# Padding blocks of two expert mixtures issued half by ACT, and the loads of experts 4 to 7 moved from POOL to the sync engine's queue

## The chip, the cores and the metric

The kernel runs on one core of one Trainium2 chip. The metric is device time in microseconds (us) of one execution; three runs of the kernel before gave 2494.53, 2498.32 and 2499.14 us, median 2498.32 us. The engines are named as in the profile: PE (TensorE, with PEld for its weight loads), DVE (VectorE), ACT (ScalarE), POOL (GpSimd) and SP (the sync engine, which only issues DMAs). A small q behind a name (SPq, ACTq) marks an instruction of the engine's own sequencer: a DMA issue, a register load, a wait.

## The reference, cut to what matters

`x` has 4096 tokens of 256 values. Four blocks run one behind the other, each with a residual:

```
x = x + four transformer layers(layernorm(x))           # the function attention() of the kernel
x = x + L0_ffn(layernorm(x))                            # 8 experts, 256 -> 256, best of 8 per token
x = x + L1_attn(layernorm(x))                           # a gated unit, token by token here
x = x + L1_ffn(layernorm(x))                            # 8 experts, 256 -> 1024 -> 256, best of 8
```

Both mixtures send each token to one expert, the one with the highest router probability, and scale what it gives by that probability:

```
idx  = argmax(softmax(xt @ Wr + br));  gate = max(softmax(...))
y[t] = gate[t] * (relu(xn[t] @ W1[idx[t]] + b1[idx[t]]) @ W2[idx[t]] + b2[idx[t]])     # second mixture
```

## The kernel before, in words

`attention()` takes the four layers and is not touched. `tail()` holds the rest, in these stages.

**Router of the first mixture** (lines 1263 to 1283 on ACT, 1440 to 1447 on POOL, 1646 to 1661 on DVE). Eight chunks of 512 tokens; POOL scatters each token's row with an indirect DMA (line 1432) into a DRAM array `order1`, in which every expert has a region of 4224 rows. The function `tables(0)` on DVE (line 1610 on) turns the counts into three small tables: `fill_i`, the row at which each expert's tokens end; `row_i` and `owner_i`, the first row and the expert of each of 39 slots of 128 rows.

**Padding blocks.** The last slot of an expert is seldom full, so 128 rows of a constant are written behind each expert's tokens, eight blocks for the eight experts: function `fill` on SP (lines 1016 to 1021). It waits for the tables (line 1019), and for each expert loads a row number into a register (line 1020) and issues one DMA from DRAM to DRAM (line 1021): 130 KB a block for `order1`, 257 KB for `order2` of the second mixture. SP then waits for all eight, and for all scatters, before it fetches the first slot.

**The long middle stage** (lines 1177 to 1210 on PE, 1312 to 1368 on ACT, 1495 to 1506 on POOL, 1712 to 1746 on DVE). Ten chunks of four slots run through the first mixture's experts, the gated unit and the router of the second mixture, all in a software pipeline whose order is written out by hand. SP fetches a slot's rows at line 1030, 39 times, each after the slot four earlier has been used. POOL scatters the results to `order2` (line 1504, by line 1432).

**Weights of the second mixture.** Each expert has two matrices of 1 MB, loaded by `load` (lines 976 and 977) to its own part of `w_all`, which lies on memory that earlier stages give up one after the other. Experts 0 to 3 lie on what is free by then and are loaded by SP between the fetches of slots 8, 12, 16 and 20 (lines 1031 to 1035). Experts 4 to 7 lie on `su`, `sv`, `rt_hi`, `rt_lo`, `rt_c`, `ew`, `eb` and the small tables, and are loaded by POOL, behind the last of its scatters: it waits for the last users of that memory (lines 1508 to 1512; for expert 7 the tables too), and issues each load once the one before has landed (line 1517). `w_in` counts the loads up, 32 for an expert. SP loads the bias `b2` (line 1037) when PE has ended its last matrix product of the gated unit.

**Second mixture** (from line 1215 on PE, 1372 on ACT, 1520 on POOL, 1749 on DVE). After the second tables come the eight padding blocks of `order2`; then SP waits for all scatters and blocks (lines 1053 to 1055), and the 39 slots run one after the other: PE multiplies the transposed rows by `W1` (line 1230), turns the next slot's rows (1238), multiplies by `W2` (1244) and turns the hidden rows (1251). It waits for `w_in` of the slot's expert (line 1226); experts come in ascending order. SP fetches the rows of slot n + 1 (line 1047, after the transposes of slot n - 1) and the rest of slot n (line 1051). POOL sends the results out (line 1527).

Of the kernel before, what the change touches and what calls it, by code (L numbers as in the profile page):

```python
# [11 lines left out]
P = 128  # L12
# [14 lines left out]
NX = 8  # L27
# [5 lines left out]
SLOTS = NT + NX - 1  # L33
NCH = (SLOTS + CT - 1) // CT
REGION = S + P
# [787 lines left out]
def tail(nc, d, out, x, w_all, ident, bank):  # L823

    with ExitStack() as ctx:
# [94 lines left out]
        def ints(name, p, *shape):  # L920
# [7 lines left out]
        fill_i = [ints(f"fill_i{i}", 1, NX) for i in range(2)]  # L928
# [3 lines left out]
            tables fill_1 fill_2 in1_a in1_b in1_c in1_d rows_0 xs0_pe xs0_act y0_pe y0_dve l0_dve  # L932
            moments_b small_b rows_b ahead turned_b hi_b lo_b u_pe u_act prod o_pe o_dve ob_done uv_hi uv_lo uv_in
            moments_c small_c rows_c turned_c evac_c logits_c expd_c picked_c ranks_c part_c dest_c sent_c0 sent_c1 sent_c2
            pool2 held2 held3 w_late w_in b2_in n_in0 n_in1 r_in0 r_in1
            xs_pe xs_act hr_pe hr_dve ht_pe ht_act y_pe y_dve out0 out1""".split()
        s = {n: ctx.enter_context(nc.semaphore("f_" + n)) for n in names}
        x_in = d["L0_attn_x"].rearrange("b (c t p) e -> p (b c) t e", p=P, t=CT)
        out_rows = out.rearrange("b s e -> (b s) e")
        order1 = nc.dram_tensor("order1", [NX * REGION + P, PAY1], F32).ap()  # L940
        order2 = nc.dram_tensor("order2", [NX * REGION + P, PAY], F32).ap()
# [32 lines left out]
        def load(eng, e, done):  # L974

            eng.dma_start(w1[:, e, :, :], d["L1_ffn_W1"][e].rearrange("(k p) f -> p k f", p=P)).then_inc(s[done], 16)
            eng.dma_start(w2[:, e, :, :], d["L1_ffn_W2"][e].rearrange("(k p) f -> p k f", p=P)).then_inc(s[done], 16)

        @block.sync
        def _(sp):  # L980
            def small_in(to, what, done):
                sp.dma_start(to, what, allow_slow_non_contiguous=True).then_inc(s[done], 16)

            for c in range(3):
                sp.dma_start(x0[:, c], x_in[:, c]).then_inc(x0_in[c], 16)
            for i, (w, b) in enumerate((("L0_ffn_router_w", "L0_ffn_router_b"), ("L1_ffn_Wr", "L1_ffn_br"))):
                small_in(rw[:, i, :, :], d[w].rearrange("(k p) n -> p k n", p=P), "rw_in")
                small_in(rb[:, i, :], d[b].partition_broadcast(P), "rw_in")
            small_in(prio[:, :], d["c_prio"].partition_broadcast(P), "rw_in")
            small_in(region[:, :], d["c_region"].partition_broadcast(P), "consts_in")  # L990
            small_in(slot_no[:, :], d["c_slot"].partition_broadcast(P), "consts_in")
            small_in(token[:, :], d["c_token"], "consts_in")
            small_in(low[:, :], d["c_low"], "consts_in")
            for c in range(3, NC):
                sp.wait_ge(s["added"], c - 2)
                sp.dma_start(x0[:, c % 3], x_in[:, c]).then_inc(x0_in[c % 3], 16)
            sp.dma_start(order1[NX * REGION:NX * REGION + P, :], d["c_fill1"]).then_inc(s["trash_in"], 16)
            sp.dma_start(order2[NX * REGION:NX * REGION + P, :], d["c_fill2"]).then_inc(s["trash_in"], 16)
            for k in range(EH):
                sp.dma_start(ew_x[:, k], d["L0_ffn_expert_w"][:, k * P:(k + 1) * P, :].rearrange("x p n -> p x n")).then_inc(s["ew_in"], 16)  # L1000
            sp.dma_start(eb[:, :, :].rearrange("p x n -> p (x n)"),
                         d["L0_ffn_expert_b"].rearrange("x n -> (x n)").partition_broadcast(P)).then_inc(s["eb_in"], 16)
            for i, name in enumerate(("L1_attn_u_w", "L1_attn_v_w")):
                sp.dma_start(uv_whole[:, i], d[name].rearrange("(k p) n -> p k n", p=P)).then_inc(s["uv_in"], 16)
            sp.dma_start(ow[:, :, :], d["L1_attn_o_w"].rearrange("(k p) n -> p k n", p=P)).then_inc(s["at_in"], 16)
            for to, name in ((ub, "L1_attn_u_b"), (vb, "L1_attn_v_b")):
                small_in(to[:, :], d[name].rearrange("(k p) -> p k", p=P), "at_in")
            heads = d["L1_attn_t_zero"].rearrange("(m h) o -> h (m o)", h=2)
            for h in range(2):
                small_in(tz[64 * h:64 * h + 64, :], heads[h].partition_broadcast(64), "at_in")  # L1010
            sp.dma_start(ob[:, :], d["L1_attn_o_b"].partition_broadcast(P)).then_inc(s["at_in"], 16)
            for i, name in enumerate(("L1_ffn_ln_g", "L1_ffn_ln_b")):
                small_in(lng[:, i, :], d[name].rearrange("(k p) -> p k", p=P), "e2_in")
            small_in(b1[:, :, :], d["L1_ffn_b1"].rearrange("x (f p) -> p x f", p=P), "e2_in")

            def fill(i, to, what, done):

                sp.wait_ge(s["tables"], i + 1)
                for e in range(NX):
                    r = sp.value_load(fill_i[i][0:1, e:e + 1], min_val=0, max_val=NX * REGION - P)  # L1020
                    sp.dma_start(to[bass.ds(r, P), :], d[what]).then_inc(s[done], 16)

            fill(0, order1, "c_fill1", "fill_1")
            sp.wait_ge(s["trash_in"], 32)
            sp.wait_ge(s["sent_a"], 16 * NT)
            sp.wait_ge(s["fill_1"], 16 * NX)
            for n in range(SLOTS):
                after(sp, s["l0_dve"], n - CT + 1)
                r = sp.value_load(row_i[0][0:1, n:n + 1], min_val=0, max_val=NX * REGION)
                sp.dma_start(in1[:, n % CT, :], order1[bass.ds(r, P), :]).then_inc(in1_in[n % CT], 16)  # L1030
                e, part_of = divmod(n - 8, CT)
                if part_of == 0 and 0 <= e < NX // 2:
                    if e:
                        sp.wait_ge(s["w_in"], 32 * e)
                    load(sp, e, "w_in")
            sp.wait_ge(s["u_pe"], 8 * NCH)
            sp.dma_start(b2[:, :, :].rearrange("p x e -> p (x e)"),
                         d["L1_ffn_b2"].rearrange("x e -> (x e)").partition_broadcast(P)).then_inc(s["b2_in"], 16)
            fill(1, order2, "c_fill2", "fill_2")

            def source(n):
                r = sp.value_load(row_i[1][0:1, n:n + 1], min_val=0, max_val=NX * REGION)
                return order2[bass.ds(r, P), :]

            def fetch_rows(n):
                after(sp, s["xs_pe"], n - 1)
                sp.dma_start(in_n[n % 2], source(n)[:, 0:E]).then_inc(s[f"n_in{n % 2}"], 16)

            def fetch_rest(n):
                after(sp, s["y_dve"], n - 1)  # L1050
                sp.dma_start(in_r[n % 2], source(n)[:, E:PAY]).then_inc(s[f"r_in{n % 2}"], 16)

            for b in range(3):
                sp.wait_ge(s[f"sent_c{b}"], 16 * sum(tiles_of(c) for c in range(b, NCH, 3)))
            sp.wait_ge(s["fill_2"], 16 * NX)
            fetch_rows(0)
            for n in range(SLOTS):
                if n + 1 < SLOTS:
                    fetch_rows(n + 1)
                fetch_rest(n)  # L1060

        @block.tensor
        def _(pe):
# [196 lines left out]
        def _(act):  # L1260
            A = nc.scalar.activation

            for k in range(NC + 1):
                if k < NC:
                    act.wait_ge(s["small_a"], k + 1)
                    after(act, s["turned_a"], k - 1)
                    for t in range(CT):
                        i = CT * k + t
# [17 lines left out]
            A(uv_hi[:, :, :, :], uv_whole[:, :, :, :], ACT.Copy).then_inc(s["uv_hi"], 1)  # L1286
            act.wait_ge(s["at_in"], 16 * 6)

            def norm_0(c, i):
                for n in pair_slots(c, i):  # L1290
                    act.wait_ge(in1_in[n % CT], 16 * (n // CT + 1))
                    if n % 2 == 0:
                        after(act, s["xs0_pe"], 2 * c + i)
                    ins = A(rows_0[:, n % 2, :], in1[:, n % CT, 0:E], ACT.Identity, scale=in1[:, n % CT, E + 1:E + 2],
                            bias=in1[:, n % CT, E:E + 1])
                ins.then_inc(s["rows_0"], 1)
# [15 lines left out]
            for k in range(NCH + 4):  # L1312
# [44 lines left out]
                if on(k - 4):  # L1357
                    c = k - 4
                    n = tiles_of(c)
                    act.wait_ge(s["expd_c"], 2 * c + 1)  # L1360
                    A(ex[:, 0:n, :], lg[:, 0:n, :], ACT.Exp).then_inc(s["expd_c"], 1)
                if on(k - 1):
# [4 lines left out]
                        ins = A(x1[:, c % 4, t, :], x1[:, c % 4, t, :], ACT.Identity, scale=sc[2][:, i:i + 1], bias=sc[3][:, i:i + 1])  # L1367
                    ins.then_inc(s["ahead"], 1)

            act.wait_ge(s["e2_in"], 48)  # L1370

            def step(n, b, pair):
# [13 lines left out]
                                bias=b1[:, bass.ds(e, 1), f])  # L1386
                    ins.then_inc(s["ht_act"], 1)

            act.wait_ge(s["tables"], 2)
            slots(act, step)  # L1390

        @block.gpsimd
        def _(pool):
# [101 lines left out]
            for k in range(NCH + 5):  # L1495
# [8 lines left out]
                        send(order2, pay2[:, c % 3, t, :], dest_2, CT * c + t, f"sent_c{c % 3}")  # L1504
                if on(k - 3):
                    small_c(k - 3)

            pool.wait_ge(s["w_in"], 32 * (NX // 2))
            pool.wait_ge(s["u_act"], 8 * NCH)
            pool.wait_ge(s["o_pe"], NCH)  # L1510
            pool.wait_ge(s["logits_c"], NCH)
            pool.wait_ge(s["l0_dve"], SLOTS)
            for e in range(NX // 2, NX):
                if e == NX - 1:
                    pool.wait_ge(s["tables"], 2)
                load(pool, e, "w_late")
                pool.wait_ge(s["w_late"], 32 * (e - NX // 2 + 1))
                pool.sem_inc(s["w_in"], 32)

            def step(n, b, pair):  # L1520

# [296 lines left out]
```

## Time and profile before

| what | value |
| --- | --- |
| median of three runs | 2498.32 us |
| the profiled execution's own time | 2498.8 us |
| its span, first to last instruction | 2497.0 us |
| PE busy | 2177.9 us, 87% |
| DVE, POOL, ACT busy | 1676.9, 1462.7, 1260.5 us |
| mean granted clock of PE (1 is full speed) | 0.931 |
| DMA | 153.62 MB, mean 62 GB/s |

The busy shares are averages over stages with different limits. The stages of `attention()` take the first 1700 us or so; the change lies in the last 800. The page's row of 40 slices shows PE at 3 or 4 tenths in the three slices from about 1685 to 1870 us and in the slice that begins at 2122 us, and 8 or 9 tenths between and after. So two places are to be looked at in order of time: the hand-over from the first router to the middle stage, at about 1804 to 1821 us, and that from the second router to the last stage, at about 2135 to 2164 us. The chain that ended last, read in order of time, is the view for them: it follows back from the last instruction what released what.

### The profile page before, as it was taken

What the parts mean: (1) busy time and instruction counts of PE and PEld (TensorE: products, weight loads), DVE (VectorE), ACT (ScalarE), POOL (GpSimd) and SP (SyncE); (2) the same over time, 40 slices, a digit from 0 to 9 for tenths busy, and PEclk for the clock granted to TensorE, in tenths of its full rate; (3) what the DMA queues carried; (4) which work ended last, traced back from release to release, by engine and by line L of the source; (5) the groups of instructions that cost most, each with busy time, mean ns of one, the idle gap of its engine ahead of it and who ended that gap; (6) DMA issues with size and microseconds to landing.
All of it is one profiled execution on the core that took longest, in us unless ns stands there. A gap on an engine that the chain in (4) does not pass through costs nothing. (4 is left out here: it accounts for less than half of the span.)

```text
span 2497.0 us, 30117 instructions
## 1 busy us (share of the span) xinstructions
PE 2177.9 (87%) x8896; PEld 1587.0 (64%) x8897; DVE 1676.9 (67%) x2805; ACT 1260.5 (50%) x2183; POOL 1462.7 (59%) x1133
## 2 busy tenths in 40 slices
PE   4568999999999999999999999884349999399998
PEld 2235676677677677677677667664338888266665
DVE  3687898987998998898898888703325666222222
ACT  4444666665665666665666665222235664133332
POOL 2786678777778777878877877504523565211111
PEclk9769999999999999999999999995569999699999
DMA  5311111112112113112113112005123111511110
GB/s 157 101 47 34 43 59 47 43 59 68 43 39 68 43 38 90 35 43 72 34 43 93 34 43 59 10 26 152 51 71 118 58 51 71 198 49 50 50 46 26
DMA packets 113319, 153.62 MB, mean 62 GB/s; under 512 B 31467, under 2 KB 70143, under 8 KB 112640
## 3 DMA queue, kind: packets, MB, share of 16 engines
q1 hardware_dynamic: 104480, 126.71, 17.0%
q0 software_dynamic: 8704, 25.28, 2.8%
q8 instruction: 64, 1.05, 0.2%
q14 instruction: 71, 0.58, 0.1%
HBM read 82.37 MB, written 25.56 MB: 43 GB/s over the span
## 5 line engine op out<-in xcount | busy, mean ns | idle before, releaser
L420 PE MATMUL bank<-mp_w,hid 128*128 128x256 f32 x2048 | 452.3, 379 | 0.0
L341 PE MATMUL bank<-xt,at_w 128*128 128x512 f32 x768 | 379.8, 634 | 55.4 <-DVE cosv L673 52.6
L420 PEld LDWEIGHTS bank<-mp_w,hid 128*128 128x128 f32 x2048 | 388.7, 190 | 54.4
L747 DVE TENSOR_TENSOR double<-double,tu 128x1024 f32<-128x1024 f32 x320 | 391.9, 1225 | 15.3 <-DVE double L747 1.8
L341 PEld LDWEIGHTS bank<-xt,at_w 128*128 128x128 f32 x768 | 148.5, 201 | 244.4 <-issue 144.2
L468 ACT ACTIVATE cosv<-bank,bt 128x512 f32<-128x512 f32 x192 | 130.6, 680 | 309.9 <-PE bank L341 296.9
L531 ACT ACTIVATE hid<-bank,fcb 128x512 f32<-128x512 f32 x256 | 173.2, 688 | 149.1 <-PE bank L401 148.7
L399 PE MATMUL bank<-xt_hi,fc_hi 128*128 128x512 f32 x512 | 214.7, 419 | 18.4 <-ACT hid L531 10.2
L401 PE MATMUL bank<-xt_hi,fc_lo 128*128 128x512 f32 x512 | 200.4, 391 | 0.0
L400 PE MATMUL bank<-xt_lo,fc_hi 128*128 128x512 f32 x512 | 200.0, 391 | 0.0
L1527 POOL DMA_INDIRECT out<-last,toki x39 | 38.0, 975 | 275.8 <-DVE last L1765 259.3
L483 ACT ACTIVATE xn<-x,nb,rs 128x256 f32<-128x256 f32 x256 | 132.4, 588 | 124.2 <-POOL nb L576 124.2
L688 DVE TENSOR_TENSOR x<-x,bank 128x512 f32<-128x512 f32 x128 | 84.6, 681 | 139.3 <-PE bank L420 135.7
L673 DVE SCALAR_TENSOR_TENSOR cosv<-bank,cosv 128x512 f32<-128x512 f32 x192 | 131.1, 683 | 63.2 <-ACT bank L472 62.2
L579 POOL TENSOR_TENSOR tu<-dif,rol 128x1024 f32<-128x1024 f32 x32 | 76.7, 2397 | 151.4 <-DVE double L747 151.4
L1753 DVE COPY last<-double 128x512 f32<-128x512 f32 x78 | 50.2, 686 | 152.0 <-PE double L1230 152.0
L1244 PE MATMUL bank<-w_all,last 128*128 x624 | 142.9, 383 | 2.5 <-ACT last L1385 2.5
L1230 PE MATMUL double<-w_all,last 128*128 x312 | 143.4, 603 | 1.8 <-ACT last L1377 1.2
L472 ACT ACTIVATE bank<-cosv,magic 128x512 f32<-128x512 f32 x192 | 132.9, 692 | 6.2
L399 PEld LDWEIGHTS bank<-xt_hi,fc_hi 128*128 128x128 f32 x512 | 96.1, 188 | 60.9 <-ACT hid L531 23.2
L469 ACT ACTIVATE ring<-bank,bq 128x512 f32<-128x512 f32 x192 | 130.4, 679 | 0.0
L357 PE MATMUL bank<-ham,heads 128*128 128x512 f32 x256 | 120.9, 617 | 8.7 <-DVE xt_lo L681 8.7
(223 smaller groups left out, 4813.4 us busy)
## 6 DMA issues: line engine op xcount, KB each, us to landing
rol<-ring SPq DMA_DIRECT2D x96, 448.0 KB, 3.4
filt<-c_filter SPq DMA_DIRECT2D x32, 512.0 KB, 4.0
w_all<-L_ffn_W SPq DMA_DIRECT2D x8, 1024.0 KB, 6.7
w_all<-L_ffn_W POOLq DMA_DIRECT2D x8, 1024.0 KB, 7.8
rol<-ring SPq DMA_DIRECT2D x192, 32.0 KB, 3.0
in<-order SPq DMA_DIRECT2D x39, 130.0 KB, 2.1
last<-order SPq DMA_DIRECT2D x39, 129.0 KB, 2.1
last<-order SPq DMA_DIRECT2D x39, 128.0 KB, 2.1
```

Source lines behind the costliest of these rows:

```text
L341: mm = pe.matmul(C[i % 2], at_w[:, k, j, P * e:P * e + P], xt1[:, k, :], start=(k == 0), stop=(k == EH - 1))
L399: pe.matmul(C[f % 2], hi, xt2_hi[:, k, :], start=(k == 0), stop=False)
L400: pe.matmul(C[f % 2], hi, xt2_lo[:, k, :], start=False, stop=False)
L401: mm = pe.matmul(C[f % 2], lo, xt2_hi[:, k, :], start=False, stop=(k == EH - 1))
L420: mm = pe.matmul(D[b][:, t * E:(t + 1) * E], hid[:, f, at:at + P], mp_w[:, f, :], start=False, stop=(t == 1 and f == FC - 1))
L472: A(C[i % 2], to, ACT.Identity, bias=magic[:, 0:1]).then_inc(s["w_act"], 1)
L483: ins = A(to(t), xc[:, g % NC, t, :], ACT.Identity, scale=rs[i][:, t:t + 1], bias=nb[i][:, t:t + 1])
L531: A(hid[:, f, :], C[f % 2], ACT.Gelu, bias=fcb[:, f:f + 1]).then_inc(s["gelu"], 1)
L673: V.scalar_tensor_tensor(out=to, in0=C[i % 2], scalar=ROUND, in1=to, op0=ALU.subtract, op1=ALU.subtract).then_inc(s["f_dve"], 1)
L747: V.tensor_tensor(o, i0, i1, f).then_inc(s["ham_step"], 1)
L1230: mm = pe.matmul(bank[1 + q][:, :], xn_t[:, k, :], w1[:, bass.ds(e, 1), k, 512 * q:512 * q + 512].rearrange("p x f -> p (x f)"), start=(k ...
L1244: mm = pe.matmul(bank[5][:, 0:E], h_t[:, f, :], w2[:, bass.ds(e_down, 1), f, :].rearrange("p x n -> p (x n)"), start=(f == 0), stop=(f == ...
```

## The change

SP issues the padding blocks of experts 0, 2, 4 and 6 and ACT those of experts 1, 3, 5 and 7, for both mixtures; both engines wait for the tables, load each row number into a register of their own and raise the same semaphore. The loads of experts 4, 5 and 6 are issued by SP behind its last fetch of the middle stage and ahead of `b2` and of the second padding blocks; the load of expert 7 is issued by SP in the slot loop, behind the fetches of slots 0 and 1. Each waits for the one before, as before, and for the last users of its memory. POOL's waits, loads and counting go.

```diff
+        def fill(eng, first, i, to, what, done):
+            eng.wait_ge(s["tables"], i + 1)
+            for e in range(first, NX, 2):
+                r = eng.value_load(fill_i[i][0:1, e:e + 1], min_val=0, max_val=NX * REGION - P)
+                eng.dma_start(to[bass.ds(r, P), :], d[what]).then_inc(s[done], 16)
         # SP
-            def fill(i, to, what, done):
-                sp.wait_ge(s["tables"], i + 1)
-                for e in range(NX):
-                    r = sp.value_load(fill_i[i][0:1, e:e + 1], min_val=0, max_val=NX * REGION - P)
-                    sp.dma_start(to[bass.ds(r, P), :], d[what]).then_inc(s[done], 16)
-            fill(0, order1, "c_fill1", "fill_1")
+            fill(sp, 0, 0, order1, "c_fill1", "fill_1")
...
+            for e in range(NX // 2, NX - 1):
+                sp.wait_ge(s["w_in"], 32 * e)
+                if e == NX // 2:
+                    sp.wait_ge(s["u_act"], 8 * NCH)
+                    sp.wait_ge(s["o_pe"], NCH)
+                if e == NX - 2:
+                    sp.wait_ge(s["logits_c"], NCH)
+                    sp.wait_ge(s["l0_dve"], SLOTS)
+                load(sp, e, "w_in")
             sp.wait_ge(s["u_pe"], 8 * NCH)
             sp.dma_start(b2[:, :, :].rearrange("p x e -> p (x e)"),
                          d["L1_ffn_b2"].rearrange("x e -> (x e)").partition_broadcast(P)).then_inc(s["b2_in"], 16)
-            fill(1, order2, "c_fill2", "fill_2")
+            fill(sp, 0, 1, order2, "c_fill2", "fill_2")
...
                 fetch_rest(n)
+                if n == 0:
+                    sp.wait_ge(s["w_in"], 32 * (NX - 1))
+                    load(sp, NX - 1, "w_in")
         # ACT, ahead of its first slot of the middle stage
             act.wait_ge(s["at_in"], 16 * 6)
+            fill(act, 1, 0, order1, "c_fill1", "fill_1")
         # ACT, behind the middle stage
+            fill(act, 1, 1, order2, "c_fill2", "fill_2")
             act.wait_ge(s["e2_in"], 48)
...
-            act.wait_ge(s["tables"], 2)
             slots(act, step)
         # POOL
-            pool.wait_ge(s["w_in"], 32 * (NX // 2))
-            pool.wait_ge(s["u_act"], 8 * NCH)
-            pool.wait_ge(s["o_pe"], NCH)
-            pool.wait_ge(s["logits_c"], NCH)
-            pool.wait_ge(s["l0_dve"], SLOTS)
-            for e in range(NX // 2, NX):
-                if e == NX - 1:
-                    pool.wait_ge(s["tables"], 2)
-                load(pool, e, "w_late")
-                pool.wait_ge(s["w_late"], 32 * (e - NX // 2 + 1))
-                pool.sem_inc(s["w_in"], 32)
```

## Rows read from the trace of the kernel before

**Rows 1.** Chain that ended last, first hand-over: start us, us, what.

```profile
1803.89 0.19 DVE row_i L1644
...
1805.10 0.62 SPq L1021
...
1809.09 0.52 SPq L1021
...
1814.20 2.37 DMA order<-c_fill
...
1817.37 0.38 SPq L1030
...
1818.51 2.04 DMA in<-order
```

**Rows 2.** The same chain at the second hand-over.

```profile
2142.69 0.18 DVE row_i L1644
...
2143.60 0.59 SPq L1021
...
2147.52 0.53 SPq L1021
...
2152.64 3.75 DMA order<-c_fill
...
2157.54 6.63 DMA last<-order
...
2166.14 6.56 PE double L1230 x8
```

**Rows 3.** Waits of ACT at both: waited for, us in total, times, longest.

```profile
ACT rows L1294 <- DMA in<-order: 23.1, 2, 22.6
...
ACT last L1377 <- PE double L1238: 31.9, 1, 31.9
```

**Rows 4.** A line's sequencer instructions on SP and ACT: ns min/median/max.

```profile
L1020 SPq TENSOR_LOAD <-fill_i x8: 264/269/482, 1804.1 to 1813.5; - x8
...
L1381 ACTq TENSOR_LOAD <-owner_i x9: 277/279/288, 2195.8 to 2259.7; - x9
```

**Rows 5.** One DMA queue in 1804:1818 and in 2143:2157: packets, MB, share of engines.

```profile
q1 hardware_dynamic: 256, 1.07, 28.7%
...
q1 hardware_dynamic: 256, 2.11, 39.5%
```

**Rows 6.** Timeline of PE and POOL near the second hand-over: start, us, what, [idle].

```profile
2111.39 5.45 PE L1113 MATMUL bank<-ow,su 128*128 128x256 f32 x24 [0.50 <-DVE su L1686]
...
2129.19 2.73 PE L1073 MATMUL bank<-rw,rt_c 128*128 128x8 f32 x12 [0.96 <-ACT rt_c L1339]
...
2153.48 0.71 POOL L976 DMA_DIRECT2D w_all<-L_ffn_W  x1 [9.91 <-DMA w_all<-L_ffn_W]
```

**Rows 7.** Timeline of SP: an expert's load, and the bias b2.

```profile
1878.16 0.43 SPq L976 DMA_DIRECT2D w_all<-L_ffn_W  x1
1878.63 0.48 SPq L977 DMA_DIRECT2D w_all<-L_ffn_W  x1
...
2109.99 0.34 SPq L1037 DMA_DIRECT2D b<-L_ffn_b  x1
```

**Rows 8.** The two weight DMAs of 1878 us, from issue to landing.

```profile
DMA to landing us min/median/max: 5.8/7.0/8.3
```

**Rows 9.** Stretches: length, busy PE PEld DVE ACT POOL, PEclk, DMA share, GB/s.

```profile
1881.50:1885.50 4.00, 4.00 (x20) 3.33 (x19) 2.16 (x6) 3.02 (x6) 0.00 (x0) 1.00 1.04 374
2110.00:2116.00 6.00, 5.25 (x25) 4.62 (x26) 4.43 (x20) 2.09 (x3) 0.00 (x0) 1.00 0.47 176
...
2119.00:2124.00 5.00, 2.54 (x20) 2.44 (x20) 2.29 (x15) 0.23 (x1) 4.28 (x8) 0.67 0.30 113
2129.00:2137.00 8.00, 3.78 (x16) 3.56 (x16) 3.29 (x22) 0.36 (x2) 4.02 (x4) 0.50 0.33 127
2145.00:2153.00 8.00, 0.00 (x0) 0.00 (x0) 0.00 (x0) 0.00 (x0) 0.00 (x0) 0.50 1.03 408
```

More of the change, by code:

```diff
@@ L934, in tail @@
             moments_c small_c rows_c turned_c evac_c logits_c expd_c picked_c ranks_c part_c dest_c sent_c0 sent_c1 sent_c2
-            pool2 held2 held3 w_late w_in b2_in n_in0 n_in1 r_in0 r_in1
+            pool2 held2 held3 w_in b2_in n_in0 n_in1 r_in0 r_in1
             xs_pe xs_act hr_pe hr_dve ht_pe ht_act y_pe y_dve out0 out1""".split()
```

## The prediction, made before the changed kernel ran

> **What bounds the kernel now.** I read the page's row of slices first: PE is 8 or 9 tenths busy almost everywhere behind the four layers, except from about 1685 to 1870 us and in the slice that holds 2135 to 2164 us. Then the chain that ended last, in order of time, through these two places, and then SP's and POOL's timelines, the DMA queues and the DMA share of short stretches.
>
> First hand-over [rows 1]. DVE ends the tables at 1804.1. SP issues the eight blocks of `order1` at 1805.10 to 1814.20, the fourth at 1809.09: the later seven intervals average 1.30 us, of which the DMA issue is 0.5 and the rest is the register load. The last block lands 2.37 us behind its issue, at 1816.57, SP issues the first fetch at 1817.37, and the second, at 1818.51, lands 2.04 us later and lets ACT start. ACT has been idle for 22.6 us by then [rows 3]. Everything in this stretch is a queue of one engine; no arithmetic lies in it.
>
> Second hand-over [rows 2]. The tables end at 2142.87; the eight blocks of `order2` go out from 2143.60 to 2152.64, the fourth at 2147.52, and the last lands 3.75 us later, at 2156.39. The fetch of slot 0 is issued at 2157.54, 1.15 us behind that landing, and takes 6.63 us, where the fetch of [rows 1], about as large (128 against 130 KB), took 2.04. POOL has issued expert 5's load at 2153.48 [rows 6]: the fetch stands behind 2 MB of weights in the same DMA engines. PE begins at 2166.14, at half clock: eight matmuls in 6.56 us. ACT has waited 31.9 us [rows 3].
>
> From there PE is fed without a gap to the end, so what the change wins or loses is the shift of the first fetch's landing, at each of the two places; the stages between and behind keep their instructions. A microsecond at the first hand-over moves every later stage, POOL's scatters and the second tables included.
>
> **Part 1: half of the blocks of `order1` to ACT.** SP's queue loses four register loads and four DMAs, and its last issue comes where the fourth came: 1814.20 - 1809.09 = 5.1 us earlier. ACT issues the other four. No DMA in this trace is issued by ACT, so its price is bounded: the register load costs it 279 ns against SP's 269 [rows 4], which gives 1.30 us a block if the DMA costs it the same 0.5 us; if it costs what POOL's issue of a weight load costs, 0.71 us [rows 6], a block is 1.5 and the gain is 5.1 - 4 x 0.2 = 4.3 us. Below 1.30 there is nothing to win, as SP ends its half then. I take SP's price, being the nearest row. Nothing of ACT is delayed: what stands behind its four issues is the read of the first fetch, which can't come before the blocks have landed. Are the DMA engines free enough? The eight blocks took 28.7% of 14 us [rows 5], 4.0 us, less than the 5.1 us in which they are now issued. So the issue still bounds them. Gain 5.1 us (4.3 to 5.1).
>
> The sequencer's 1.30 us a block stand against 0.5 us of the DMA engines (4.0 over eight, [rows 5]). The Trainium skill speaks against this part: on the page DMA: Bandwidth & Descriptors, section Issuing engines are not separate DMA queues, it says that DMAs of several engines run on the same 16 DMA engines and that starting them from two engines saves only the sequencer's time, usually small against the DMA. By that rule part 1 would win next to nothing and the sum below would be 5.7 us; the trace has the two times the other way round at this place.
>
> **Part 2: loads of experts 4 to 6 to SP.** This empties the DMA engines for the first fetch: the difference of 6.63 and 2.04 us is 4.6 us, if all loads but the last have ended by then. The cost is nothing on SP itself, which waited for the tables with an empty queue; it gets six DMAs of 0.43 to 0.48 us [rows 7], about 3 us in a stretch of 25. What counts is when the data is through, since SP's ring now holds load 6, then `b2`, then its four blocks.
>
> The three loads follow each other. An SP load took from 1878.16 to the landing of its second half, 1878.63 + 8.3 = 1886.9 [rows 7, 8]: 8.8 us. Of those, 2.1 MB at 374 GB/s [rows 9] make 5.6 us of full DMA engines; about 1.9 lie ahead of the data and 1 behind. Load 4 waits for the last use of `su`, PE's end at 2116.84 [rows 6]. In its time POOL's scatters take another 0.30 x 5 = 1.5 us of the DMA engines [rows 9], in that of load 5 the next ones 0.33 x 8 = 2.6 us. So load 4 runs 2117.0 to 2127.3; load 5 from 2127.5, with 8.8 + 2.6, to 2138.9; load 6, whose other condition (router products, 2131.92, [rows 6]) is long met, is issued at 2139.1, `b2` at about 2140.1 rather than 2109.99 [rows 7]. `b2` is wanted by DVE alone, past the first slot's matmuls, more than 20 us later. SP is back at its wait for the tables 2.8 us before they end at 2142.9; if each load takes 1.4 us longer, this cover is gone and every further microsecond delays the blocks.
>
> Experts 4 to 6 are not used until about half of the 39 slots are done, so PE's wait on weights (line 1226) stays met. Load 7, 5.6 us of the DMA engines, now stands ahead of the fetch of slot 2 in SP's ring. PE transposes slot 2 only after slot 0's eight matmuls, which begin 2.0 us behind the first fetch's landing and take 6.56 us [rows 2], and slot 1's (half that or more): at least 11.8 us behind that landing. The fetch of slot 2 has load 7 ahead of it, issued at about 2158, and lands by 2158 + 8.8 + 0.3 = 2167, 8.6 us behind the same point. That is covered by 3 us. POOL loses its eight DMAs and its waits, and had nothing behind them on the path.
>
> **Part 3: half of the blocks of `order2` to ACT.** By the issue alone this is again 2152.64 - 2147.52 = 5.1 us. But the DMA engines have now to move, from 2139.1 + 1.8 = 2140.9 on: load 6, 5.6 us; `b2`, 0.47 x 6 = 2.8 us [rows 9]; eight blocks, 39.5% of 14 us = 5.5 us [rows 5]. That ends at 2154.8, and with some 0.9 us behind the data the last block lands at 2155.7. By bytes at the rate of the mixed stretch, 408 GB/s [rows 9], it is 5.26 MB, 12.9 us: 2153.8, landing at 2154.7. I take 2155.2. The issue-bound end would be 2147.52 + 3.75 = 2151.3 or, if the landing itself is shorter without company, 2150.6. In the other direction: loads as slow as POOL's, 9.91 us from the last issue to the landing [rows 6] and 11.5 in all, would put load 6 at 2140.4 and the last block at 2157.
>
> From 2155.2: 1.15 us to the fetch, 2.1 us for it (load 7 is issued behind it), landing at 2158.5 instead of 2152.64 + 3.75 + 1.15 + 6.63 = 2164.2. Gain 5.7 us.
>
> **Sum.** 5.1 + 5.7 = 10.8 us off the span, 2497.0 to 2486.2; with the 1.8 us around the span (2498.8 - 2497.0), 2488.0. The profiled run stands 0.5 us above the median of the runs shown, so the median comes to 2487.5. PE's clock, half at its start in both places [rows 2], and the two slots in which it rises are the same before and after, as PE still idles over 15 us ahead of them.
>
> **Rivals.**
> A, issue-bound: the DMA engines keep up, as loads meet the scatters in their gaps or the mix is faster than the sum. The last block lands at 2150.6 to 2151.3 and the second hand-over wins 9.6 to 10.3 us; in all 14.7 to 15.4 us, about 2483.4. For it: a load leaves the DMA engines idle for 3.2 of its 8.8 us, which the scatters may use. Against: even loads of 8.8 us without any addition put load 6 at 2134.9, its data and `b2` at 2136.7 to 2145.1, and then the blocks' own 5.5 us end at 2150.9, so that only the luckiest case gets there.
> B, one of the first terms fails: ACT's DMA issue is dear, or SP and ACT hinder each other, say 2 us a block (each DMA 1.2 us, well over POOL's 0.71, [rows 6], the farthest row). Then part 1 wins 5.1 - 2.8 = 2.3 us, part 3's issue is hidden behind the DMA queue anyway, sum 8.0 us: 2490.3. For: no row of ACT issuing exists. Against: the register load costs both the same. Its far end is that two queues win nothing at all in part 1, the DMA engines needing the 1.30 us of a block that its issue takes: 5.7 us, 2492.6. Against that stand their 0.5 us a block [rows 5]; it has 0.02 of this rival's chance. The rule of the Trainium skill quoted above would give this.
> C, the other side, slower: the loads are stretched by the scatters and by each other so that SP still waits for load 5 when the tables end, and its blocks start behind load 6 and `b2`. Each load's cycle enters twice before load 6 is issued, so the last block lands at 2117.0 + 2c + 1.8 + 13.9 + 0.9. Slower than before begins where that passes 2156.4 + 4.6 + 5.1 = 2166.1, at a cycle of c = 16.2 us; POOL's, with weaker company, is 11.5. At c = 19 the kernel is 5.5 us slower: 2503.8.
> D, no change that can be measured: cycles of 13.8 us and more (c = 14.9 gives a gain of 2.7, 2495.6), or a DMA-loaded middle stage in which the small steps between router and tables slow down by as much as the hand-over wins. POOL and PE work in that stretch; but loads 0 to 3 ran beside the same kinds of steps already.
>
> **Chances.** The forecast, gain 8.5 to 13 us: 0.60. A: 0.18. B: 0.13. D: 0.06. C: 0.03. A measurement of this kernel tells about 0.2%, 5 us, from no change. Faster by more than that: 0.60 + 0.18 + 0.13 = 0.91, and 0.01 of D for its near end, 0.92; within: 0.05; slower: 0.03. The range reaches from A's middle to B's far end: 2483 to 2491.5.
>
> **What would show it.** In the chain of the changed kernel the first fetch of the middle stage issued at about 1812.3; ACT's four DMAs at 1.3 us each. SP's timeline with loads at about 2112, 2122 and 2134 (all 5.1 us earlier than in the reckoning above) and `b2` at 2135. The second tables at 2137.8; the blocks issued by 2143 but landing late, 6 us and more behind their issue on SP and less on ACT; the first fetch about 2.1 us; PE's first slot at about 2155.4. The DMA share full from load 6 to the last block. If SP's last block lands within 4 us of its issue, the queue step is wrong (A); if ACT's blocks are 2 us apart, B; if SP's first second-stage block is issued well behind the tables, C. A step between the two hand-overs that isn't a pure shift of 5.1 us would break the assumption on which all of it rests.

## The result, and the profile after

The changed kernel takes 2493.71 us, median of 20 runs (2491.75 to 2495.91), against 2498.98 us of the kernel before in 20 runs (2494.53 to 2501.75). The ratio is 0.9981, with a 95% interval of 0.9974 to 0.9988. So it is 5.3 us faster, and not the 10.8 us that were forecast; 2493.71 lies above the range. The profiled execution took 2495.47 us, 1.8 us more than its median.

The chain that ended last, first hand-over, answering to [rows 1]: start us, us, what.

```profile
1806.24 0.19 DVE row_i L1647
...
1807.44 0.63 SPq L984
...
1811.46 3.25 DMA order<-c_fill
...
1815.49 0.38 SPq L1031
...
1816.64 2.09 DMA in<-order
```

and the second, answering to [rows 2]:

```profile
2140.96 0.18 DVE row_i L1647
...
2141.87 0.60 SPq L984
...
2145.80 9.21 DMA order<-c_fill
...
2155.81 2.08 DMA last<-order
...
2159.84 5.90 PE double L1243 x8
```

SP now issues four blocks at each place. The last one lands 3.25 us behind its issue where it was 2.37, and 9.21 us where it was 3.75; the fetch behind it takes 2.08 us where it took 6.63. Timeline of SP between, answering to [rows 7]:

```profile
2115.51 0.39 SPq L976 DMA_DIRECT2D w_all<-L_ffn_W  x1
...
2126.47 0.37 SPq L976 DMA_DIRECT2D w_all<-L_ffn_W  x1
...
2137.08 0.37 SPq L976 DMA_DIRECT2D w_all<-L_ffn_W  x1
...
2138.01 0.58 SPq L1047 DMA_DIRECT2D b<-L_ffn_b  x1
2141.87 4.46 SPq L984 DMA_DIRECT2D order<-c_fill  x4
```

ACT's own DMA issues in its timeline, the first to the last of four at each place:

```profile
1807.40 4.43 ACTq L984 DMA_DIRECT2D order<-c_fill  x4
...
2141.85 4.26 ACTq L984 DMA_DIRECT2D order<-c_fill  x4
```

The chain doesn't show all that was lost. It ends with POOL's last scatter, which starts 11.60 us ahead of the end of the span, where before it was 7.00. What lies there are sequencer instructions; the long one is the DRAIN at the end of POOL's part of the program. The line of the program's end in the changed kernel, POOL's part (ns min/median/max, start):

```profile
L825 POOLq COMPARE_BRANCH  x1: 38/38/38, 2484.2 to 2484.2; - x1
L825 POOLq DRAIN  x1: 9051/9051/9051, 2484.4 to 2484.4; - x1
```

and in the kernel before:

```profile
L825 POOLq COMPARE_BRANCH  x1: 38/38/38, 2492.1 to 2492.1; - x1
L825 POOLq DRAIN  x1: 4477/4477/4477, 2492.3 to 2492.3; - x1
```

The DRAIN with which POOL ends its program takes 9.05 us instead of 4.48, and every other engine waits for it. The account of both profiled executions, in us, from the starts in their timelines:

| stretch | before | after | difference |
| --- | --- | --- | --- |
| start to the first tables | 1804.07 | 1806.42 | +2.35 |
| tables to the read of the second fetched slot, ACT | 16.50 | 12.34 | -4.16 |
| to the second tables | 322.29 | 322.37 | +0.08 |
| to PE's first transposes of the last stage | 21.44 | 16.90 | -4.54 |
| to PE's last group of products | 317.45 | 316.68 | -0.77 |
| to POOL's last scatter | 8.25 | 7.39 | -0.86 |
| to the end | 7.00 | 11.60 | +4.60 |

The sum is -3.30. The first row holds only code that is the same in both; over all kernels profiled here the first tables end between 1803.55 and 1806.42, so it is the spread of an execution. Without it the sum is -5.65, close to the 5.3 us between the medians. The two hand-overs won 8.7 us, two small effects behind them 1.6, and POOL's DRAIN took 4.6 back.

### The profile page after: what moved, and what is told of

It is laid out like the page before. It is cut to its first block and busy times, and to the rows that moved or that the text cites. A ratio compares the mean times of both kernels' runs of the same rounds, so it can differ in the third digit from the quotient of the medians.

```text
span 2493.7 us, 30115 instructions
## 1 busy us (share of the span) xinstructions
PE 2177.3 (87%) x8896; PEld 1589.6 (64%) x8897; DVE 1676.2 (67%) x2805; ACT 1260.5 (51%) x2183; POOL 1456.0 (58%) x1125
## 5 line engine op out<-in xcount | busy, mean ns | idle before, releaser
L341 PE MATMUL bank<-xt,at_w 128*128 128x512 f32 x768 | 374.4, 626 | 59.0 <-DVE cosv L673 56.4
L1257 PEld LDWEIGHTS bank<-w_all,last 128*128 128x128 f32 x624 | 116.8, 192 | 17.8 <-issue 3.2
```

The lines of the kernel that those rows point to most:

```text
L341: mm = pe.matmul(C[i % 2], at_w[:, k, j, P * e:P * e + P], xt1[:, k, :], start=(k == 0), stop=(k == EH - 1))
L1257: mm = pe.matmul(bank[5][:, 0:E], h_t[:, f, :], w2[:, bass.ds(e_down, 1), f, :].rearrange("p x n -> p (x n)"), start=(f == 0), stop=(f == ...
```

## The experiments

Three questions: what is each part worth, what makes the blocks of `order2` land late, and what sets the length of POOL's last DRAIN. "Hand-over 1" and "2" are the second and fourth rows of the table.

**Part by part.** e1 has the blocks halved and the loads of before:

```diff
 # the changed kernel, with SP's loads of experts 4 to 7 taken out, and on POOL:
+            pool.wait_ge(s["w_in"], 32 * (NX // 2))
...
+                load(pool, e, "w_late")
```

> Both sets of padding blocks halved between SP and ACT, all loads of experts 4 to 7 left on POOL. Theory: the gain at the first hand-over (tables to first rows at ACT) is 4.2 us as in the changed kernel, 16.5 to 12.3; at the second, load 4 (2.1 MB) and the blocks (2.1 MB) go through the DMA engines together at about 408 GB/s, so the last block lands some 1.8 us earlier only, and the fetch still takes over 6 us behind load 5. POOL's DRAIN at the end of the program takes 4.5 us as before, because POOL still issues its direct DMAs. Sum: 6.0 us faster than before. Rival (the long DRAIN of 9.05 us in the changed kernel comes with the blocks on ACT, with the code's layout, or by chance of one run): DRAIN about 9 us, sum 1.5 us faster.

Measured: 2492.03 us, ratio to before 0.9969 (0.9957 to 0.9982). Hand-over 1 took 12.37 us. The second, by the chain of waits:

```profile
2144.30 8.18 DMA order<-c_fill
2153.28 4.71 DMA last<-order
```

The last block lands 8.18 us behind its issue, beside load 4; the fetch takes 4.71 us where it took 6.63, still beside load 5, and hand-over 2 took 18.50 us instead of 21.44, 2.9 us won where 1.8 were expected. POOL's last DRAIN took 4477 ns, to the nanosecond that of before. The halved blocks leave the DRAIN as it was.

e2 has the loads alone; all blocks are issued by SP:

```diff
-            for e in range(first, NX, 2):
+            for e in range(NX):
...
-            fill(act, 1, 0, order1, "c_fill1", "fill_1")
...
-            fill(act, 1, 1, order2, "c_fill2", "fill_2")
...
+            act.wait_ge(s["tables"], 2)
```

> Loads of experts 4 to 7 on SP as in the changed kernel, all sixteen padding blocks on SP. Theory: nothing at the first hand-over; at the second the last block is issued 2152.6 in the frame of before and lands within 4 us, as load 6 and b2 are through by then; the fetch takes 2.1 us instead of 6.6, and the first two slots take 0.7 us less: 5 us won. POOL's DRAIN at the end takes 9 us instead of 4.5, as POOL issues no direct DMA: 4.6 us lost. Sum within 1 us of before. Rival (the DRAIN has another cause): 4.5 us of DRAIN, 5 us faster.

Measured: 2497.97 us, ratio 0.9997 (0.9988 to 1.0007). The second hand-over in its chain:

```profile
2155.06 3.11 DMA order<-c_fill
2159.00 1.99 DMA last<-order
```

Hand-over 2 took 16.18 us, 5.3 less than before, and the DRAIN 9051 ns: the moved loads win the fetch and pay it back at the end. As a whole they are worth nothing that could be measured. Alone, the halved blocks (e1) are as good as the full change or better. e2 shows one thing more. Against the changed kernel it differs at the second hand-over only in that all eight blocks of `order2` are SP's, and this hand-over took 16.18 us, where the changed kernel took 16.90 (and 15.94 in e11 below, with the same code there). So behind load 6 and `b2` halving these blocks, part 3, was worth nothing.

**The queue in the DMA engines.** e3 puts `b2` back ahead of load 4 and lets load 6 go behind the first fetches, and load 7 one slot later:

```diff
-            for e in range(NX // 2, NX - 1):
-                sp.wait_ge(s["w_in"], 32 * e)
...
+            sp.wait_ge(s["u_pe"], 8 * NCH)
...
+            sp.wait_ge(s["u_act"], 8 * NCH)
+            sp.wait_ge(s["o_pe"], NCH)
+            for e in (NX // 2, NX // 2 + 1):
+                sp.wait_ge(s["w_in"], 32 * e)
+                load(sp, e, "w_in")
...
-                if n == 0:
-                    sp.wait_ge(s["w_in"], 32 * (NX - 1))
-                    load(sp, NX - 1, "w_in")
+                if n < 2:
+                    sp.wait_ge(s["w_in"], 32 * (NX - 2 + n))
+                    load(sp, NX - 2 + n, "w_in")
```

> The changed kernel with b2 ahead of load 4 again and load 6 moved behind the first fetches, load 7 one slot later. Theory (the queue of load 6 and b2 in the DMA engines delays the blocks): the blocks of the second hand-over are issue-bound, the last lands 3.5 to 4 us behind its issue instead of 9.2, the whole kernel is 5 us faster than the changed one, 10 us faster than before; the DRAIN stays at 9 us. Rival (DRAM-to-DRAM blocks from two queues are slow by themselves): the landing stays at 7 us or more and the gain over the changed kernel is under 2 us.

Measured: 2489.71 us, ratio to before 0.9963 (0.9949 to 0.9977), 4.0 us faster than the changed kernel by the medians. Its chain:

```profile
2143.73 6.02 DMA order<-c_fill
2150.55 2.08 DMA last<-order
```

Hand-over 2 took 13.71 us, 3.2 less than in the changed kernel. The queue of load 6 and `b2`, moved together here, is shown as a cause, and so is half of the rival: with nothing ahead of them the last block still lands 6.0 us behind its issue (5.2 to 6.0 in e5 to e10, with the same code there) and not within 3.5 to 4. The stretch of these blocks in e3 and in the changed kernel (columns as in [rows 9]); of e3, as a whole and in quarters:

```profile
2141.00:2149.00 8.00, 0.00 (x0) 0.00 (x0) 0.00 (x0) 0.00 (x0) 0.00 (x0) 0.50 0.74 263
2141.00:2143.00 2.00, 0.00 (x0) 0.00 (x0) 0.00 (x0) 0.00 (x0) 0.00 (x0) 0.50 0.83 280
2143.00:2145.00 2.00, 0.00 (x0) 0.00 (x0) 0.00 (x0) 0.00 (x0) 0.00 (x0) 0.50 0.86 280
2145.00:2147.00 2.00, 0.00 (x0) 0.00 (x0) 0.00 (x0) 0.00 (x0) 0.00 (x0) 0.50 0.98 370
2147.00:2149.00 2.00, 0.00 (x0) 0.00 (x0) 0.00 (x0) 0.00 (x0) 0.00 (x0) 0.50 0.30 123
```

and of the changed kernel:

```profile
2141.00:2149.00 8.00, 0.00 (x0) 0.00 (x0) 0.13 (x1) 0.00 (x0) 0.00 (x0) 0.50 1.07 395
```

In the changed kernel the DMA engines are full throughout. In e3 the mean of 0.74 hides two parts: for 6 us they are 0.89 busy, nearly full at the end, and in the last 2 us the blocks' data runs out. The shares add up to 5.9 us of full DMA engines, for blocks that two queues issue in 4.5 us. So most of the lateness that is left in e3 is the blocks' own queue. Why the share is only 0.83 to 0.86 in the first 4 us stays open.

e12 asks the same from the other side: e3 with the blocks of `order2` on SP alone.

```diff
-            for e in range(first, NX, 2):
+            for e in range(first, NX, 2 - i):
...
-            fill(act, 1, 1, order2, "c_fill2", "fill_2")
...
+            act.wait_ge(s["tables"], 2)
```

> The kernel of e3 with all eight blocks of order2 on SP again, those of order1 still halved. With no load in the DMA engines, the last block is issued 9.0 us behind the first and lands 3.1 us later; against e3 (4.0 and 6.0) that is 2.1 us later at the second hand-over: 15.8 us from the tables to PE instead of 13.7. If halving the blocks of order2 were worth its 5.1 us of issue: 18.8 us. If nothing, because the blocks' own writing bounds them: 13.7.

Measured: 2493.32 us in its one execution. Its chain:

```profile
2149.05 3.56 DMA order<-c_fill
2153.43 2.11 DMA last<-order
```

Hand-over 2 took 16.40 us, against 13.71: halving these blocks is worth 2.7 us where 5.1 us of issue are saved. The rest comes back as landing time, 6.0 instead of 3.6 us.

**POOL's DRAIN.** e4 gives load 7 back to POOL, two direct DMAs (DMAs whose rows are not picked by an index, as a scatter's are):

```diff
 # SP's load of expert 7 in the slot loop is taken out, and on POOL:
+            pool.wait_ge(s["tables"], 2)
+            pool.wait_ge(s["w_in"], 32 * (NX - 1))
+            load(pool, NX - 1, "w_late")
...
```

> The changed kernel with only the load of expert 7 (two direct DMAs) issued by POOL, behind the second tables. Theory in its strong form (any direct DMA of POOL ahead of the slot loop makes the final DRAIN short): DRAIN 4.5 us, though load 7 now stands near the first fetch, which costs up to 4 us. If the DRAIN goes by the number of direct DMAs: 9.05 - 4.57 x 2/8 = 7.9 us. Rival (cause elsewhere): 9 us.

Measured: 2493.35 us, ratio 0.9978 (0.9969 to 0.9988). The DRAIN took 6601 ns: shorter, though none of the three lengths that I had worked out. Hand-over 2 took 19.48 us, 2.6 more than in the changed kernel, as load 7 stands beside the blocks and the fetch.

e5, e6 and e7 are e3 with 8, 2 and 24 small direct DMAs of POOL at the end of its work in the four layers:

```diff
...
+            for i in range(8):      # 2 in e6, 24 in e7
+                pool.dma_start(spare[i], d["c_fill1"][:, 0:16]).then_inc(s["spare_out"], 16)
+            pool.wait_ge(s["spare_out"], 16 * 8)
```

> The kernel of e3 with eight small direct DMAs (8 KB each, DRAM to DRAM, to an array that nothing reads) issued by POOL at the end of its work in the four layers, where it idles 50 us. Theory (POOL's final DRAIN goes by how many DMAs, or descriptors, POOL has issued in the program, not by what lies near the end): DRAIN 4.5 us if it is the count of DMAs that decides, as the kernel before had eight direct ones; somewhere between 4.5 and 9.05 if it is their descriptors. 2485.1 us in the first case. Rival (only direct DMAs close to the slot loop shorten it, or the loads' size does): DRAIN 9.05, 2489.7 us.

> The same with two small DMAs. By the count of DMAs: DRAIN 6.6 us, as with the two halves of load 7 in e4. By size or nearness: 9.05. By descriptors: between.

> The same with 24 small DMAs. If the DRAIN falls on with the count it is below 4.5 us; if it is a position in a ring that comes round, it may be long again, up to 9 us; if there is a floor, 4.5 us.

Measured: 2489.99 us for e5 (0.9968, 0.9957 to 0.9979), which is e3's time; one execution each of e6 and e7 gave 2491.66 and 2489.41. POOL's last DRAIN took 9038, 9040 and 9038 ns: the count over the whole program is not what decides, and my theory fell. But there is a second DRAIN, at the end of the four layers' block. In e5:

```profile
L88 POOLq DRAIN  x1: 723/723/723, 1632.0 to 1632.0; - x1
...
L830 POOLq DRAIN  x1: 9038/9038/9038, 2479.1 to 2479.1; - x1
```

in e7:

```profile
L88 POOLq DRAIN  x1: 2030/2030/2030, 1639.9 to 1639.9; - x1
...
L830 POOLq DRAIN  x1: 9038/9038/9038, 2478.3 to 2478.3; - x1
```

24 DMAs make that first DRAIN 2030 ns, 85 ns each; 8 make it 723 ns, 90 each. The difference, 1307 ns for 16 DMAs, is 82 ns each, and so is that from 2 to 8; of e6:

```profile
L88 POOLq DRAIN  x1: 232/232/232, 1630.3 to 1630.3; - x1
```

In the last block POOL has issued 71 scatters to `order1` and `order2` and 39 to the output, 110 in all, and 9051 / 110 = 82 ns. So where all its DMAs have landed when it begins, as here, a DRAIN of POOL costs about 0.08 us for each DMA that POOL has issued since its last DRAIN.

e8 is e3 with loads 6 and 7 issued by POOL once PE has transposed slot 0:

```diff
 # SP's loads of experts 6 and 7 in the slot loop are taken out, and on POOL:
+            pool.wait_ge(s["xs_pe"], 1)
+            for e in range(NX - 2, NX):
+                pool.wait_ge(s["w_in"], 32 * e)
+                load(pool, e, "w_late")
...
```

> The kernel of e3 with loads 6 and 7 issued by POOL once PE has transposed slot 0, so that POOL issues four direct DMAs of 1 MB and none of them before the first fetch has landed. By the count of DMAs the DRAIN is between 4.5 and 6.6 us, some 5.5; the second hand-over as in e3 (13.7 us from tables to PE). Sum 2489.7 - 3.5 = 2486.2 us. Rival: DRAIN 9.05, 2489.7.

Measured: 2486.25 us, ratio 0.9957 (0.9941 to 0.9972), DRAIN 6764 ns. At 82 ns each that is 82 DMAs, and 80 in e4, 54 in the kernel before, out of 114, 112 and 118. So it looks as if POOL had settled a part of the older ones on the way where weight loads stand between the scatters, but not in step with their number: two of these DMAs shortened the DRAIN as much as four. How they do it, and whether it is by their size, stays open; the small ones of e5 to e7 stood ahead of the earlier DRAIN and can't tell.

e9 tests the count directly, with one line in e3, where POOL idles 34 us:

```diff
 # POOL, behind its last scatter of the middle stage
+            pool.drain()
```

> The kernel of e3 with one drain of POOL behind its last scatter of the middle stage, where POOL then idles 34 us. Theory: POOL's DRAIN settles what its DMAs since the last DRAIN have left, at 0.082 us each (9.05 us for 110, 2.03 for 24, 0.72 for 8), and large direct DMAs had made it settle part of them earlier. So the added DRAIN takes 71 x 0.082 = 5.8 us or less, hidden, and the last one 39 x 0.082 = 3.2 us: 5.8 us faster than e3, 2483.9. Rival (the last DRAIN has a length of its own): 9.05 us, no gain.

Measured: 2483.78 us, ratio 0.9941 (0.9926 to 0.9957), 5.9 us faster than e3. Its two DRAINs:

```profile
L1519 POOLq DRAIN  x1: 8722/8722/8722, 2135.5 to 2135.5; - x1
...
L825 POOLq DRAIN  x1: 3249/3249/3249, 2478.5 to 2478.5; - x1
```

3249 / 39 = 83 ns. The added one takes 8.7 us and not 5.8. Its record begins while POOL's last scatters of the stage are still to be written out:

```profile
2137.34 0.98 POOL L1443 DMA_INDIRECT order<-pay,dest  x1 [0.30 <-issue]
```

From the end of this scatter, 2138.32, to the end of the DRAIN it is 5.9 us, and the same in e10, as the count gives. POOL had nothing to do in that time.

e10 adds a drain behind each slot's scatter but the last:

```diff
+                if not isinstance(n, int) or n < SLOTS:
+                    pool.drain()
```

> The same, and a drain of POOL behind each slot's scatter but the last. Theory: each takes 0.1 to 0.3 us of POOL's 7 us of idling, the last DRAIN well under 1 us: 8.5 us faster than e3, 2481.2, 17 us faster than before. Rival: a drain in the loop waits until its scatter has landed and delays something, or the last DRAIN keeps its length: no better than e9.

Measured: 2482.47 us (2480.32 to 2482.62), ratio 0.9932 (0.9918 to 0.9946), the fastest kernel of this study: 16.5 us faster than before and 11 faster than the changed one.

```profile
L1519 POOLq DRAIN  x1: 8729/8729/8729, 2134.8 to 2134.8; - x1
L1531 POOLq DRAIN  x38: 2387/2830/3474, 2172.1 to 2467.3; - x38
L825 POOLq DRAIN  x1: 120/120/120, 2478.5 to 2478.5; - x1
```

The 38 drains take 2.8 us each, ten times or more what I had expected and about what a scatter needs to land (2.5 us), so they seem to wait for it. Of POOL's 7 us of idling a slot that is less than half, and the last DRAIN is down to 0.12 us. Between the medians e10 wins 1.3 us over e9, between the profiled spans 3.2; with four and five runs that difference isn't told closer.

e11 puts the one drain into the changed kernel and alters nothing else (the line of e9):

> The changed kernel itself with the one drain of e9 and nothing else. Theory: its last DRAIN falls from 9.05 to 3.2 us, 2493.7 - 5.8 = 2487.9 us. So the DRAIN alone, 4.6 us longer than before, separates the measured from the forecast kernel, for the most part. Rival: unchanged, 2493.7.

Measured: 2488.44 us, ratio 0.9956 (0.9941 to 0.9971). The last DRAIN took 3249 ns, and the kernel is 5.3 us faster than the changed one, with 5.8 expected. By this the DRAIN alone moves the measured time from outside of my range into it. The added DRAIN, hidden in 37.6 us of POOL's idling, is longer than the count of 71 gives:

```profile
L1523 POOLq DRAIN  x1: 11677/11677/11677, 2136.6 to 2136.6; - x1
```

From the end of POOL's last scatter of the stage (2139.50) this one takes 8.8 us, where e9 and e10 have 5.9. POOL's last scatters there land 6.9 to 7.5 us behind their start, beside load 6 and `b2`, and in e9 2.3 to 3.5. That this DRAIN waited for their landing is a guess; no run separates such a wait from the count.

## Why the prediction was wrong, step by step

**The step that failed** is the sentence at the end of part 2: "POOL loses its eight DMAs and its waits, and had nothing behind them on the path." It had its last DRAIN behind them, on the path of every engine, and without the large loads among its DMAs that takes 9.05 instead of 4.48 us. This is 4.6 of the 5.5 us by which the forecast gain was too large. In the profiled executions the two hand-overs fell 0.94 and 1.16 us short besides, and 1.63 us that I had not forecast came back in the last stage. The forecast took the end of the program as unchanged because its instructions were; I had not looked at what lies between the last scatter and the end of the span, 7.00 us in the kernel before, of which 4.48 are this DRAIN. None of the rivals had it. The range has a slip of its own: it is said to reach to B's far end, which by B's own sum is 2492.6 and not 2491.5; the measured time lies above both.

**Part 1**, forecast 5.1 us (4.3 to 5.1), gave 4.16. ACT's issue cost what SP's does, as taken: four in 4.43 us against SP's 4.53. The size missed is the landing: 3.25 us instead of 2.37. It comes with the halving, as e1 has 3.23 and e2, with all eight on SP, 2.38. I had compared 4.0 us of DMA work with 5.1 us of issue and taken "less" for "not slowed". The rival B, a dear issue on ACT, did not happen, nor its far end. Of the rule of the Trainium skill that I quoted (DMA: Bandwidth & Descriptors, section Issuing engines are not separate DMA queues) the trace bears out the part that the queues share the engines: of 5.1 us saved on the sequencer 0.9 came back as landing time. The saving was not small at this place, as 4.16 us were left of it.

**Part 2.** The loads ran as worked out: 21.6 us from load 4's issue to load 6's, forecast 22.1, and SP was back at its wait 2.5 us ahead of the tables, forecast 2.8. The fetch fell to 2.08 us (2.1). The fetch of slot 2, behind load 7, delayed nothing.

**Part 3.** The mechanism, a queue of load 6, `b2` and the blocks in the DMA engines, was right: e3 takes load 6 and `b2` out of it and wins 3.2 us at that place. The size was 1.5 us off: the last block landed at 2155.0, which in the frame of the kernel before (its second tables 1.7 us later) is 2156.7, not 2155.2. Less 0.4 us, by which the steps from there to PE were shorter than taken, that is the difference between 5.7 and the 4.54 us measured. The end of the DMA engines' work shows which term it was:

```profile
2152.50:2153.00 0.50, 0.00 (x0) 0.00 (x0) 0.00 (x0) 0.00 (x0) 0.00 (x0) 0.50 1.09 461
2153.00:2153.50 0.50, 0.00 (x0) 0.00 (x0) 0.00 (x0) 0.00 (x0) 0.00 (x0) 0.50 0.17 66
```

They work until 2153.0, 15.9 us behind load 6's issue, and the sum of DMA time in part 3 gave 15.7. The last block lands 2.0 us behind that and not 0.9, which is 1.1 us; a further 0.5 us is the step from this sum, 2155.7, to the 2155.2 that I took between it and the one by bytes. Of the 5.7 us forecast for parts 2 and 3 together, 4.6 were part 2's; e2 has 5.26 us from part 2 alone, so part 3 in the changed kernel gave nothing on top. Rival A, issue-bound, is out, and e3 shows that it would not have held with nothing ahead of the blocks either.

**What came on top.** 0.77 us in the last stage, nearly all in the first two slots: the first eight matmuls took 5.90 us instead of 6.56, the granted clock of PE rising from 0.50 to 1.00 1.4 us sooner behind its start. This is spread, not the change: in e11 and e2 the same eight matmuls took 6.61 and 6.68 us, in e3 5.50. And 0.86 us at the last scatter, which came 7.39 us behind the start of PE's last products instead of 8.25; the kernels in which POOL issues all four late loads (before, e1) show 8.25, all others 7.3 or 7.4, e5 with its eight small DMAs too. I had neither, and don't explain the second. Rivals C and D were not met; the middle stage took 322.37 us against 322.29.

## What to carry to other kernels

When DMAs are moved off POOL, look at the sequencer's rows of the line that ends its program as well as at the chain: the DMAs that it has issued since its last DRAIN are paid at the next one, and at the end of this kernel all engines wait for it. A drain of POOL where it idles anyway, here one line in a gap of 34 us, was worth as much as the whole change. When blocks are issued from two queues, take the landing time anew at the double rate; a transfer moved out of one wait's way is worth the least where it lands in the same DMA engines just ahead of another.

## What the runs showed of the hardware that I had not expected

With its DMAs landed, POOL's DRAIN took 82 to 90 ns for each DMA that POOL had issued since the one before: 723 ns for 8, 2030 for 24, 3249 for 39, 9051 for 110 (and 232 for 2, where an empty one took 307 to 318); each further DMA added 82 ns. It was the same to within 13 ns in seven kernels with 110. With weight loads among them it was shorter (4477 ns for 118, 6601 for 112, 6764 for 114), and the three that began behind POOL's 71 scatters, before the last of them had landed, took 8.7 us twice and 11.7 us once. DMAs issued by SP or ACT didn't count. Eight DRAM-to-DRAM blocks of 257 KB, issued in 4.5 us from two queues with nothing ahead of them, took 5.9 us of full DMA engines, kept them 0.89 busy over 6 us and landed the last 6.0 us behind its issue; issued in 9.6 us from one queue, the last landed in 3.6.
